# The last set of the cross-attention output projection in plain float32, by column halves

**Profile.** How to read it: one execution, slowest core, us unless ns; L and a number is a source line. 1 busy time by engine, 2 the same in 40 slices (tenths; PEclk the granted TensorE clock), 3 DMA queues, 4 the chain that set the end, 5 groups by cost and what they waited for, 6 DMA issues and landing times.

```text
span 162.0 us, 2958 instructions; the slowest of 8 cores (157.8 to 162.0 us)
## 1 busy us (share of the span) xinstructions
PE 153.1 (95%) x1088; PEld 133.9 (83%) x1088; DVE 114.6 (71%) x178; ACT 81.3 (50%) x205; POOL 85.9 (53%) x74
## 2 busy tenths in 40 slices
PE   6599899999999999999989999999999999989883
PEld 6345899988698969898789999989999899868772
DVE  0303736979964994478967368866987969999983
ACT  3001219596949647009001868537382899771110
POOL 4300002435606873346970053968575999989850
DMA  4699999999999999999999999999999800000001
GB/s 133 175 350 328 336 349 336 341 347 341 343 274 284 318 334 246 317 393 284 339 344 343 332 337 341 339 322 292 325 323 309 249 16 4 2 0 0 0 4 65
DMA packets 12719, 40.95 MB, mean 253 GB/s; under 512 B 1552, under 2 KB 2064, under 8 KB 12560
## 3 DMA queue, kind: packets, MB, share of 16 engines
q1 hardware_dynamic: 12704, 40.76, 77.8%
HBM read 40.49 MB, written 0.26 MB: 252 GB/s over the span
## 4 chain that ended last, share of the span: by engine, by line
PE 67%; DVE 15%; issue 6%; DMA 4%; ACT 3%; POOL 3%; SPq 0%; DVEq 0%; ACTq 0%
PE bank L358 31%; DVE WL L256 7%; PE bank L454 4%; DMA ring<-in_wSQ 4%; PE bank L318 3%; PE bank L511 3%; POOL WL L256 3%; PE bank L537 3%; PE bank L337 3%; PE bank L553 2%; PE bank L556 2%; PE bank L330 2%; PE bank L333 2%; PE bank L550 2%; ACT WH L653 2%
## 5 line engine op out<-in xcount | busy, mean ns | idle before, releaser
L256 POOL TENSOR_TENSOR WL<-ring,WH 128x512 fp32r<-128x512 f32 x34 | 53.0, 1578 | 44.9 <-ACT WH L653 44.9
L256 DVE TENSOR_TENSOR WL<-ring,WH 128x512 fp32r<-128x512 f32 x34 | 38.7, 1164 | 2.6 <-ACT WH L653 2.6
L653 ACT ACTIVATE WH<-ring 128x1024 fp32r<-128x1024 f32 x34 | 33.7, 1046 | 0.0
L358 PEld LDWEIGHTS bank<-cT,ring 128*128 128x128 f32 x256 | 29.3, 192 | 1.0 <-issue 0.8
L358 PE MATMUL bank<-cT,ring 128*128 128x128 f32 x256 | 30.1, 276 | 0.0
L358 PE MATMUL bank<-xT,ring 128*128 128x128 f32 x256 | 29.7, 275 | 0.0
L358 PEld LDWEIGHTS bank<-xT,ring 128*128 128x128 f32 x256 | 29.5, 192 | 0.3
L1097 POOL TENSOR_TENSOR cP<-cP,crec 128x512 f32<-128x512 f32 x8 | 8.7, 1085 | 18.2 <-DVE crec L964 18.1
L683 ACT ACTIVATE sP<-sP,smax 128x128 f32<-128x128 f32 x32 | 12.4, 389 | 5.2 <-DVE smax L807 5.2
L735 ACT ACTIVATE cP<-cP,cmax 128x128 f32<-128x128 f32 x32 | 12.4, 390 | 1.6 <-DVE cmax L956 1.6
L653 ACT ACTIVATE QT<-bank 128x512 f32<-128x512 f32 x8 | 4.7, 588 | 15.3 <-PE bank L358 15.3
(11 more groups left out here) (147 smaller groups left out, 248.2 us busy)
## 6 DMA issues: line engine op xcount, KB each, us to landing
ring<-in_wK SPq DMA_DIRECT2D x16, 512.0 KB, 13.4
ring<-in_wV SPq DMA_DIRECT2D x16, 512.0 KB, 13.1
ring<-in_wQ SPq DMA_DIRECT2D x16, 512.0 KB, 13.9
ring<-in_wO SPq DMA_DIRECT2D x16, 512.0 KB, 13.1
pb<-in_posbias SPq DMA_DIRECT2D x8, 256.0 KB, 14.7
ring<-in_wSO SPq DMA_DIRECT2D x2, 512.0 KB, 14.8
ffn_w<-in_ffn SPq DMA_DIRECT2D x1, 1024.0 KB, 15.7
ring<-in_wSQ SPq DMA_DIRECT2D x2, 256.0 KB, 6.5
```

The costliest lines, as they stand in the source:

```text
L256: e_.tensor_tensor(chunk(WL[j % SETS], e, n), chunk(r, e, n), chunk(WH[j % SETS], e, n).bitcast(F32), ALU.subtract)\
L358: i = mm(chunk(out, h, P), chunk(r, e)[:, h * P:(h + 1) * P], chunk(rhs, e, P), start=(e, h) == (0, 0), stop=(e, h) == (EC - 1, GH - 1))
L653: return nc.scalar.activation(dst, src, ACT.Copy)
```

**Starting point.**

| | us |
|---|---|
| device time, median of 3 runs (161.65 to 162.63) | 162.29 |
| time of the profiled execution | 163.76 |
| its span, slowest core (the others 157.8 to 160.0) | 162.0 |
| TensorE matmul busy | 153.1 (95%) |
| TensorE weight load busy, overlaps the matmuls | 133.9 (83%) |
| VectorE busy | 114.6 (71%) |
| GpSimd busy | 85.9 (53%) |
| ScalarE busy | 81.3 (50%) |

**Reference program.**

```python
x = hidden                                   # (8, 128, 512), after self-attention
h = rmsnorm(layernorm(x)) * ln_weight
q, k, v = h @ w_q.T, ctx @ w_k.T, ctx @ w_v.T    # 512 -> 32 heads x 128
score = softmax(mask(q k^T + position_bias))     # per head, 128 x 128
attn = (score @ v).reshape(b, 128, 4096)
x = x + (layernorm(x) + attn @ w_out.T)      # w_out: (512, 4096)
x = x + ffn(layernorm(x))                    # 512 -> 512, bias, a LoRA term per sequence
```

**Patch.** The last set of O leaves the list of split sets. ScalarE, VectorE and GpSimd no longer write its high and low parts, and the last group's rows are not split either: ScalarE copies them as float32 into `xT`, which the Q products no longer need by then. TensorE multiplies these rows by the set in the ring, one float32 product for each head and column half, and the two transposes of the first half row move in front of the last product of the second half.

```diff
-SPLITS = [w for w in LOADS if w[0] in ("V", "O", "SO")]
+SPLITS = [w for w in LOADS if w[0] in ("V", "O", "SO") and w != ("O", GROUPS - 1)]
...
-            H, L = split_of(("O", last))
+            r, s, loaded = slot(("O", last))
             for i, b in enumerate(bLAST):
                 c = slice(i * D // 2, (i + 1) * D // 2)
                 for h in range(GH):
                     if i == 0 and h % 2 == 0:
                         pe.wait_ge(c_ohi, GROUPS + h // 2)
-                        wait_high(pe, ("O", last), h // 2)
-                    mm(b[:, c], chunk(OTH[last % 2], h, P), chunk(H, h)[:, c], start=h == 0, stop=False)
-                for h in range(GH):
-                    if i == 0 and h % 2 == 0:
-                        pe.wait_ge(c_olo, GROUPS + h // 2)
-                    mm(b[:, c], chunk(OTL[last % 2], h, P), chunk(H, h)[:, c], start=False, stop=False)
-                if i == 1:
-                    pe.wait_ge(xn_done, 3)
-                    transposes(row[:, 0:2 * P], bT, 2, x_t)
-                for h in range(GH):
-                    if i == 0 and h % 2 == 0:
-                        wait_low(pe, ("O", last), h // 2)
-                    y = mm(b[:, c], chunk(OTH[last % 2], h, P), chunk(L, h)[:, c], start=False, stop=h == GH - 1)
+                        pe.wait_ge(s[h // 2], loaded)
+                    if (i, h) == (1, 3):
+                        pe.wait_ge(xn_done, 3)
+                        transposes(row[:, 0:2 * P], bT, 2, x_t)
+                    y = mm(b[:, c], chunk(xT, h, P), chunk(r, h)[:, c], start=h == 0, stop=h == GH - 1)
                 y.then_inc(c_half, 1)
...
-                    copy(OTH[g % 2][:, cols(heads)], b[:, cols(heads)]).then_inc(c_ohi, 1)
+
+                    dst = OTH[g % 2] if g < GROUPS - 1 else xT
+                    copy(dst[:, cols(heads)], b[:, cols(heads)]).then_inc(c_ohi, 1)
...
             c_exps(GROUPS - 1)
-            high("O", 7)
             c_out_hi(GROUPS - 2)
...
             low(dve, v, ("O", 6), 2, w_lo_dve)
-            low(dve, v, ("O", 7), 0, w_lo_dve)
-            c_out_lo(last)
-            low(dve, v, ("O", 7), 2, w_lo_dve)
...
             low(pool, g_, ("O", 6), 3, w_lo_pool)
-            lows("O", 7)
             sum_weights(3)
```

**Effect.** The edit saved 0.65% of the run time.

| | before | after |
|---|---|---|
| device time, median of 22 runs, us | 162.43 (lowest 161.51) | 161.42 (160.63 to 162.53) |
| after / before, 95% interval | | 0.9935 [0.9915, 0.9956] |
| profiled execution's own time, us | 163.76 | 160.64 |
| its span, slowest core, us | 162.0 | 158.8 |
| busy TensorE / VectorE / GpSimd / ScalarE, us | 153.1 / 114.6 / 85.9 / 81.3 | 150.8 / 110.9 / 82.6 / 79.3 |

The kernel became 0.65% faster, about 1.05 us. The spans differ by more, but the first product of the last set starts between 146.1 and 150.3 us on the eight cores before and between 146.4 and 148.1 us after, and the slowest core before happened to be the one that came latest. The mean of that start over the cores is 147.9 us before, 147.5 after, and 147.5 to 148.0 in the kernels of the experiments, 147.5 with the whole split kept, so it does not go with the split.

The account below looks back on a forecast made before the run. TensorE was taken as the bound, VectorE close behind: 3.78 us of products plus 0.25 us of transposes make 4.03 us instead of 4.93, 0.9 us less, perhaps 0.1 more; 161.3 us, 8 in 10 between 160.2 and 162.4.

Parts of the forecast that it names:

- The slower outcome: Last set's products: at 0.38 us per float32 instruction sixteen need 6.1 us, stretch 6.3 us; slower by over 1%, chance 0.06.
- sixteen float32 instructions cost TensorE more than 24 fp32r passes: Last set's products on TensorE: sixteen float32 instructions at 0.236 us take 3.78 us, more than the 24 passes they replace.
- a group of eight that took 1.89 us: Self key and value product: the only earlier float32 products of 256 columns, eight instructions, taken as 0.236 us each.
- both waits of TensorE: Before the first feed-forward product: 0.29 us for VectorE's low half and 0.57 us for the first half row; both should go.
- What follows depends on this stretch and shifts as a whole: After the first feed-forward product: everything moves with the stretch's 0.9 us; perhaps 0.1 us more from the earlier half row.
- GpSimd's freed time is off the path: Split work of the last set: time freed on GpSimd, and likewise on ScalarE, is off the path.

Follow-up runs that it names:

- the whole split kept: Changed kernel with the whole split of the last set and of its rows written as before but read by nobody; two runs, 162.63 and 162.97 us.

**Why the prediction was right.**

The main cause of the measured outcome: before the change VectorE, with GpSimd working beside it, was late with the first half of the row that the layernorm and the feed-forward need, and TensorE's transposes of this half, the rest of the last set and so the second half row waited behind it. Giving up the split of the last set removes that delay, which is worth more than the dearer products cost. With the float32 products in place and the split of the last set put back, read by nobody, the first feed-forward product came 4.89 us and VectorE's add of the second half row 4.80 us after the first product of the last set; before the change they came after 4.93 and 4.88 us, after it after 3.96 and 3.87 us.

- **The forecast of 161.3 us, within 1% and faster, was right**: 161.42 us were measured. The stretch from the first product of the last set to the first feed-forward product was forecast as 0.9 us shorter, at 4.03 us, and is 0.97 us shorter, at 3.96. The slower outcome, 163.7 us if a float32 instruction took 0.38 us, did not come: it took 0.215 us.
- **That sixteen float32 instructions cost TensorE more than 24 fp32r passes was right, the size was off.** They were put at 0.236 us each, from a group of eight that took 1.89 us; that group's time includes what the last of the eight takes to come out (1.89 us less eight times 0.215 us are 0.17 us, as in the group of fourteen after the change, issued in 3.01 us and done in 3.18). Issued one behind another they take 0.215 us, 3.44 us in all instead of 3.78. The 24 passes at 0.118 us take 2.82 us. The kernel before without its low parts, all 24 passes kept, had a stretch of 3.29 us, so the float32 form costs 0.67 us of what the split gives back. The Trainium skill, "FP8 and Floating Point Precision", section TensorE Precision Notes, gives true float32 four passes through the array, and the reduced form a truncation to fewer bits; here a float32 product of 256 columns takes 0.430 us, 3.7 times one fp32r pass (0.47 us for four), which is near the four.
- **That both waits of TensorE would go was right, but TensorE's standing before the change was twice what was named.** Only the idle times printed beside the instructions were read, 0.29 and 0.57 us. By the starts, 4.93 us less 2.82 us of passes and 0.22 us of transposes leave 1.89 us of standing, in several places; after the change 0.30 us of it are left (3.96 - 3.44 - 0.22). So 1.59 us of standing went, the dearer products took 0.62 us of that, and 0.97 us are the gain of the stretch. The misreading did no harm to the sum, which built the new stretch from its own parts: 0.34 us too much for the products, 0.03 us too much for the transposes, and nothing for the 0.30 us that TensorE still stands. That these errors cancel to 0.07 us is luck.
- **The 0.30 us were not foreseen**: TensorE waits for ScalarE's copy of the transposed first half, since the transposes stand before the last product. In all eight kernels measured the first feed-forward product starts 0.14 to 0.15 us after that copy ends. With the transposes one product earlier, the stretch was 3.54 us.
- **"What follows depends on this stretch and shifts as a whole" failed as a mechanism, though not in amount.** With the transposes one product earlier the stretch was 0.42 us shorter, and still the last products started 7.56 us after the first of the set, against 7.53: nothing was gained (the time, 0.9959 [0.9908, 1.0009] of before, is too wide to tell). The feed-forward's low rows start 1.94 us after VectorE's add of the second half row, which follows the last product of the set; this distance, 1.93 to 1.95 us, is the same in all eight kernels measured, and the shorter stretch did not change it. The change moved that add from 4.88 to 3.87 us, and this 1.01 us lies within the measured gain, 1.05 us (0.7 to 1.4). That the amount came out is luck in part: the add moved by nearly as much as the stretch, which the prediction had not worked out.
- **That GpSimd's freed time is off the path failed.** With VectorE's four operations put back and GpSimd's two left away, the second half row's add came at 3.90 us; with all put back it came at 4.80. GpSimd matters through VectorE: with both shares put back VectorE's weight split (the low part of the feed-forward weights, which it makes just ahead of the row adds) took 1.16 us, with its own alone 0.68. But leaving away VectorE's share and keeping GpSimd's gave 3.91 us as well, so one share is harmless and only the two together use up more than the half row had to spare. The Trainium skill, "GPSIMD Engine Reference", section 1. Specifications, says that GpSimd and VectorE share their interfaces to SBUF and contend when a VectorE instruction has two inputs in SBUF; the trace agrees, by these 1.16 and 0.68 us. ScalarE's high part of the set was written in both of these runs, which lost 0.04 us at most at that add, so it is indeed off the path.
- **Moving the weight split alone would not have done it.** With the old kernel and only VectorE's weight split moved behind the first half row's add, the stretch shrank to 4.10 us, but the second half row's add only to 4.58 us, and the time was 0.9995 [0.9953, 1.0038] of before. What VectorE put off then stood before the second half row.

How the two shares add up can be read from the rows. With both put back, the first half row's add came at 3.42 us, 0.90 us later than with VectorE's alone (2.52 us), and two operations of VectorE account for it: the last low part took 1.09 instead of 0.68 us and the weight split 1.16 instead of 0.68, both beside GpSimd's operations. Each share alone moves that add by only 0.53 or 0.54 us from 1.99 us, since each first uses up the 0.51 us for which VectorE waits there after the change; both together use this time up once and move it by 1.43 us. Left open is whether the split and its cheaper passes can be kept and VectorE's queue still be cleared; the kernel before without its low parts, with the second half row's add at 3.24 us, puts what that would be worth at 0.63 us more than the change at most, and no run has it.

**What to carry to other kernels.**

A dearer product on the engine that looks like the bottleneck can pay, if it spares a neighbour the preparation and that neighbour is late with what comes next: count the engine's standing by the starts of its instructions, not by the idle times printed beside them. Near the end of a kernel, find the operation whose distance to the end stays fixed (here the second half row's add) and price changes at that operation; here a stretch that was made shorter beside it gave nothing. An engine that is off the path can still set the time by slowing another one that works beside it.

**What the runs showed of the hardware.**

VectorE's two-input operations on SBUF of 128x512 float32 took 0.68 us alone and 1.16 us partly beside GpSimd; one that started with an operation of GpSimd's took 1.80 us, longer than GpSimd's own 1.27 us beside it. The rows read as if the two engines took turns: with both shares of the split put back, two such operations of VectorE started while one of GpSimd's ran and ended 0.56 and 0.55 us after its end (151.26 against 150.70 us and 152.94 against 152.39 us), and the one of 1.80 us ended 0.55 us after GpSimd's (152.54 against 151.99 us). The split of the last rows, which reads one of its inputs from PSUM, took 0.74 us for its two halves both while GpSimd worked (with both shares put back) and while it stood (with VectorE's alone).
